# Expert weights reloaded in rank order and split in the expert stage; block weights folded into the normalisation

**Profiler page.** One profiled execution on the slowest core, in us unless ns is written; L12 is line 12 of the kernel. 1 busy time (PEld: TensorE's weight loads), 2 busy tenths in 40 slices (PEclk: granted clock), 3 DMA queues, 4 the chain that ended last, 5 costly groups with the idle time before them and its releaser, 6 DMA issues. The chain is left out here.

```text
span 1019.2 us, 26724 instructions
## 1 busy us (share of the span) xinstructions
PE 747.9 (73%) x9768; PEld 633.7 (62%) x9769; DVE 707.1 (69%) x1640; ACT 469.1 (46%) x720; POOL 373.1 (37%) x324
## 2 busy tenths in 40 slices
PE   1487765787777777763424999999999999999930
PEld 1254534565555665543413989889898989898930
DVE  5389967999999999987795454454444544454538
ACT  1567735867777777744501333233333333333400
POOL 0212204756666566654301233233333333333310
PEclk9999986989999999965555999999999999999975
DMA  9568863322222222201200111111111111111139
GB/s 302 193 230 291 292 208 90 77 55 62 61 63 55 61 55 60 57 6 70 97 0 27 34 47 48 40 48 38 46 39 41 48 40 42 41 51 39 33 129 366
DMA packets 114078, 91.20 MB, mean 89 GB/s; under 512 B 57485, under 2 KB 103567, under 8 KB 114032
## 3 DMA queue, kind: packets, MB, share of 16 engines
q1 hardware_dynamic: 107216, 72.91, 23.4%
q0 software_dynamic: 6816, 17.71, 5.3%
HBM read 60.96 MB, written 30.54 MB: 90 GB/s over the span
## 5 line engine op out<-in xcount | busy, mean ns | idle before, releaser
L1395 ACT ACTIVATE phase_region<-bank,zero,s_pre 128x512 f32<-128x512 f32 x142 | 110.3, 777 | 259.1 <-PE bank L1337 259.1
L1337 PE MATMUL bank<-phase_region,expert_weights 128*128 128x128 f16 x3408 | 205.3, 220 | 1.8 <-ACT phase_region L1389 1.8
L1359 PE MATMUL bank<-expert_weights,phase_region 128*128 x1704 | 205.4, 279 | 0.4
L1337 PEld LDWEIGHTS bank<-phase_region,expert_weights 128*128 x3408 | 199.0, 98 | 4.3 <-issue 2.2
L1359 PEld LDWEIGHTS bank<-expert_weights,phase_region 128*128 128x128 f16 x1704 | 167.1, 100 | 23.5 <-issue 1.1
L1289 POOL DMA_INDIRECT expert_out<-beside_region,attn_weights x71 | 71.9, 1013 | 268.2 <-DVE beside_region L1406 256.7
L1418 DVE TENSOR_SCALAR phase_region<-phase_region,s_hid 128x512 f16<-128x512 f32 x142 | 69.0, 486 | 135.5 <-ACT phase_region L1395 135.2
L723 POOL TENSOR_TENSOR phase_region<-phase_region 128x1024 f16<-128x1024 f32 x64 | 136.4, 2131 | 7.3 <-issue 7.3
L1420 DVE SCALAR_TENSOR_TENSOR phase_region<-phase_region,s_hid 128x512 f16<-128x512 f32 x142 | 106.6, 751 | 5.1
L885 PE MATMUL bank<-phase_region 128*128 128x128 f16 x512 | 78.0, 234 | 31.1 <-ACT beside_region L836 29.0
L824 ACT ACTIVATE phase_region<-bank,pbias,s_attn 128x512 f32<-128x512 f32 x128 | 97.3, 761 | 3.4 <-POOL phase_region L723 2.4
(11 more groups left out here) (175 smaller groups left out, 1097.6 us busy)
## 6 DMA issues: line engine op xcount, KB each, us to landing
expert_weights<-in_L_ffn_w_dram SPq DMA_DIRECT2D x16, 1024.0 KB, 6.4
qk_split<-beside_region SPq DMA_DIRECT2D x64, 128.0 KB
phase_region<-qk_split SPq DMA_DIRECT2D x64, 128.0 KB, 2.3
expert_weights<-expert_out SPq DMA_DIRECT2D x8, 1024.0 KB, 13.4
v_split<-beside_region SPq DMA_DIRECT2D x8, 544.0 KB, 4.6
beside_region<-v_split SPq DMA_DIRECT2D x64, 68.0 KB, 2.3
expert_weights<-in_ctx_dram SPq DMA_DIRECT2D x4, 1024.0 KB, 10.8
residual<-in_x_dram SPq DMA_DIRECT2D x4, 1024.0 KB, 11.8
```

The costliest lines, as they stand in the source:

```text
L1337: last = nc.tensor.matmul(psb[tile.par * NQ + q][:, (f % SQ) * SLOTS:(f % SQ + 1) * SLOTS], w1_tile(e, a, c, f), xT[:, tile.par, 2 * s + c ...
L1359: last = nc.tensor.matmul(psb[4 + tile.par][:, 0:E], hid[:, tile.par, s, f, :], w2_tile(e, a, f), start=(n == 0), stop=(n == len(OUTPUT_TE ...
L1395: nc.scalar.activation(gel[:, q], psb[tile.par * NQ + q][:, :], ACT.Gelu, bias=zero1[:, :], scale=s_pre[:, :]).then_inc(gel_done, 1)
```

**Timings so far.**

| what | value |
|---|---|
| median of 3 runs | 1021.23 us (1017.46 to 1022.64) |
| profiled execution | 1020.95 us, span 1019.2 us, mean granted clock 0.888 |
| busy over the span | PE 747.9, DVE 707.1, ACT 469.1, POOL 373.1 us |
| attention, stretch 300 to 350 us | PE 36.26, DVE 50.00, ACT 36.04, POOL 30.95 us busy of 50 |
| gate and routing, stretch 500 to 550 us | PE 14.19, DVE 41.37, ACT 6.51, POOL 3.43 us busy of 50 |

**Computes.**

```
x   = x + xattn(layernorm(x), ctx, ctx)      # x, ctx: (32, 128, 256) f32, 16 heads of 16
        # blocks of 64 queries and keys; every (query block, key block) pair has
        # a softmax of its own, and pairs are summed with their count per block
h   = layernorm(x)                           # 4096 tokens of 256
p   = softmax(h @ gate_w)                    # 8 experts, the two best, renormalised
out = sum over the two best of  w_e * (gelu(h @ w1[e]) @ w2[e])   # w1 (8,256,1024), w2 (8,1024,256)
x   = x + out
```

**Modification.**

- The pieces of expert weights are no longer split in the attention units. The first loads stay (they give the largest value), and the weights are loaded a second time from memory, expert by expert.
- In routing, experts are ranked by their number of tiles, most first, and tiles are laid out in that order. Loads of ranks 0 and 1 start as soon as the ranks are known, the others in the expert stage; each rank has 8 chunks of 128x512.
- ScalarE makes rank 0's high halves in the routing stage, VectorE its low halves at the start of the expert stage. From then on each tile carries one chunk of the next rank (two in the first tile) on ScalarE and VectorE, up to tile 54.
- In the normalisation of attention, the multiplication of the reciprocals by the block weights goes; the product with the reciprocals becomes one operation per key block that multiplies by the block weight and the reciprocal.

```diff
@@ -78,7 +78,10 @@
     counts = key_block_counts(S // BLK)
     PIECE = F
     NPIECE = 2 * NX * EC
-    EXPERT_BYTES = 2 * 2 * EC * PIECE
+    RANK_PIECES = 2 * EC
+    EXPERT_BYTES = 2 * 2 * RANK_PIECES * PIECE
+    HPC = PIECE // 2
+    CHUNKS = 2 * RANK_PIECES
     P_SHIFT = 12
     assert NT * SLOTS >= 2 * T + NX * (SLOTS - 1) - (SLOTS - 1)
 
@@ -739,25 +737,15 @@
                     if step == 0:
                         dve.wait_ge(pv_done, u + 1)
                         nc.vector.reciprocal(r, po[:, :, :, D]).then_inc(dchain, 1)
-                    elif step == 1:
-                        dve.wait_ge(dchain, u * 2 + 1)
-                        nc.vector.tensor_tensor(r, r, wcoef[:, :].unsqueeze(1).broadcast_to([P, HH, 2]), ALU.mult)\
-                            .then_inc(dchain, 1)
                     else:
-                        dve.wait_ge(dchain, u * 2 + 2)
+                        dve.wait_ge(dchain, u + 1)
                         if un.o >= 1:
                             dve.wait_ge(normed, u)
-                        nc.vector.tensor_tensor(t, po[:, :, :, 0:D], r.unsqueeze(3).broadcast_to([P, HH, 2, D]),
-                                                ALU.mult).then_inc(weighed, 1)
-
-                def weights_lo(un):
-
-                    dve.wait_ge(wp_hi, un.u + 1)
-                    nc.vector.scalar_tensor_tensor(
-                        WS[:, bass.ds(un.b * (2 * PIECE) + (PIECE + un.h * HPC), HPC)],
-                        WSF[:, bass.ds(un.b * PIECE + (PIECE + un.h * HPC), HPC)], wsc[:, bass.ds(un.b, 1)],
-                        WS[:, bass.ds(un.b * (2 * PIECE) + un.h * HPC, HPC)], ALU.mult, ALU.subtract)\
-                        .then_inc(wp_split, 1)
+                        for k in range(2):
+                            last = nc.vector.scalar_tensor_tensor(t[:, :, k, :], po[:, :, k, 0:D], wcoef[:, k:k + 1],
+                                                                  r[:, :, k:k + 1].broadcast_to([P, HH, D]),
+                                                                  ALU.mult, ALU.mult)
+                        last.then_inc(weighed, 1)
 
                 def maximum(un, n):
                     dve.wait_ge(scores, un.u * 2 + (n + 1))
@@ -803,8 +789,6 @@
                         if ob_of.o >= 2:
                             dve.wait_ge(o_proj, ob_of.b)
                         nc.vector.tensor_copy(oT[:, 0].rearrange("p c n -> p (c n)"), psb[OT][:, 0:E]).then_inc(o_hi, 1)
-                    if un.next(-1).exists():
-                        weights_lo(un.next(-1))
                     if un.h == 0 and ob_of.exists():
                         dve.wait_ge(o_hi, ob_of.b + 1)
                         nc.vector.tensor_tensor(oT[:, 1].rearrange("p c n -> p (c n)"), psb[OT][:, 0:E],
@@ -841,12 +825,6 @@
                         if pr.o >= 2:
                             act.wait_ge(pv_done, pr.u - 1)
                         nc.scalar.activation(ph[:, pr.h, 0], prob[pr.h], ACT.Copy).then_inc(p_hi, 1)
-                    if un.exists():
-                        if un.o >= 2:
-                            act.wait_ge(wp_split, un.b * 2 - 1)
-                        nc.scalar.activation(WS[:, bass.ds(un.b * (2 * PIECE) + un.h * HPC, HPC)],
-                                             WSF[:, bass.ds(un.b * PIECE + (PIECE + un.h * HPC), HPC)], ACT.Copy,
-                                             scale=wsc[:, bass.ds(un.b, 1)]).then_inc(wp_hi, 1)
 
                 units(act, body)
 
@@ -1118,8 +1101,45 @@
         UP = 8
         EXPO = 127 + 9 - UP
 
-        (rchain, c_mm, rank_mm, list_set, list_mm, exped) = sems(
-            "rchain", "c_mm", "rank_mm", "list_set", "list_mm", "exped")
+        (rchain, c_mm, rank_mm, list_set, list_mm, exped, ranked, w_in, wp_hi, wp_split) = sems(
+            "rchain", "c_mm", "rank_mm", "list_set", "list_mm", "exped", "ranked", "w_in", "wp_hi", "wp_split")
+
+        def f32_chunk(rank, k):
+
+            at = (NX - 1) * RANK_PIECES if isinstance(rank, int) and rank == 0 else rank * RANK_PIECES
+            return WSF[:, bass.ds(at * PIECE + ((k // 2 + 1) * PIECE + k % 2 * HPC), HPC)]
+
+        def f16_chunk(rank, k, s):
+            return WS[:, bass.ds(rank * (RANK_PIECES * 2 * PIECE) + (k // 2 * 2 * PIECE + s * PIECE + k % 2 * HPC), HPC)]
+
+        def chunk_scale(k):
+            m = W1 if k < CHUNKS // 2 else W2
+            return sc[:, m:m + 1]
+
+        def weights_hi(act, rank, k):
+            if k == 0:
+                act.wait_ge(w_in, rank * 32 + 32)
+            if not isinstance(rank, int) or rank > 0:
+                act.wait_ge(wp_split, rank * CHUNKS + (k // 2 * 2 - 1))
+            nc.scalar.activation(f16_chunk(rank, k, 0), f32_chunk(rank, k), ACT.Copy, scale=chunk_scale(k))\
+                .then_inc(wp_hi, 1)
+
+        def weights_lo(dve, rank, k):
+            dve.wait_ge(wp_hi, rank * CHUNKS + (k + 1))
+            nc.vector.scalar_tensor_tensor(f16_chunk(rank, k, 1), f32_chunk(rank, k), chunk_scale(k),
+                                           f16_chunk(rank, k, 0), ALU.mult, ALU.subtract).then_inc(wp_split, 1)
+
+        def load_rank(sp, rank):
+
+            if rank >= 1:
+                sp.wait_ge(w_in, rank * 32)
+            if rank == NX - 1:
+                sp.wait_ge(wp_split, CHUNKS)
+            e = sp.value_load(rank_expert[0:1, rank:rank + 1], min_val=0, max_val=NX - 1)
+            at = ((NX - 1 if rank == 0 else rank) * RANK_PIECES + 1) * PIECE
+            for m, w in enumerate((w1, w2)):
+                sp.dma_start(WSF[:, at + m * EC * PIECE:at + (m + 1) * EC * PIECE].rearrange("p (c n) -> p c n", n=w.shape[2]),
+                             w[bass.ds(e, 1)].rearrange("a (c p) n -> p (a c) n", p=P)).then_inc(w_in, 16)
         with nc.Block() as block:
             @block.vector
             def _(dve):
@@ -1156,9 +1176,19 @@
                 link(nc.vector.tensor_scalar(nti, psb[1][:, 0:NX], float(SLOTS - 1), None, ALU.add))
                 link(nc.vector.tensor_scalar(nti, nti, int(math.log2(SLOTS)), None, ALU.logical_shift_right))
                 link(nc.vector.tensor_copy(ntf, nti))
-                link(nc.vector.tensor_tensor_scan(ncum, ntf, ntf, 0.0, ALU.add, ALU.bypass))
-                link(nc.vector.tensor_tensor(first_slot, ncum, ntf, ALU.subtract))
-                link(nc.vector.tensor_scalar(first_slot, first_slot, float(SLOTS), None, ALU.mult))
+                link(nc.vector.scalar_tensor_tensor(key, ntf, float(NX), iota8, ALU.mult, ALU.subtract))
+                link(nc.vector.tensor_tensor(ahead[:, 0], key.unsqueeze(1).broadcast_to([P, NX, NX]),
+                                             key.unsqueeze(2).broadcast_to([P, NX, NX]), ALU.is_gt))
+                link(nc.vector.tensor_tensor(ahead[:, 1], ahead[:, 0], ntf.unsqueeze(1).broadcast_to([P, NX, NX]), ALU.mult))
+                link(nc.vector.tensor_reduce(rank_first.rearrange("p a e -> p (a e)"),
+                                             ahead.rearrange("p a e f -> p (a e) f"), AX.X, ALU.add))
+                nc.vector.tensor_scalar(first_slot, rank_first[:, 1], float(SLOTS), None, ALU.mult)
+                link(nc.vector.tensor_tensor(holder, rank_first[:, 0].unsqueeze(1).broadcast_to([P, NX, NX]),
+                                             iota8.unsqueeze(2).broadcast_to([P, NX, NX]), ALU.is_equal))
+                nc.vector.tensor_tensor(end_unit, rank_first[:, 1], ntf, ALU.add)
+                link(nc.vector.tensor_tensor(holder, holder, iota8.unsqueeze(1).broadcast_to([P, NX, NX]), ALU.mult))
+                link(nc.vector.tensor_reduce(rank_id, holder, AX.X, ALU.add))
+                nc.vector.tensor_copy(rank_expert[0:1, :], rank_id[0:1, :]).then_inc(ranked, 1)
                 link(nc.vector.tensor_tensor(place.rearrange("p (b n) -> p b n", n=NX),
                                              psb[0][:, 0:B * NX].rearrange("p (b n) -> p b n", n=NX),
                                              first_slot.unsqueeze(1).broadcast_to([P, B, NX]), ALU.add))
@@ -1181,7 +1211,7 @@
                                                        2.0 ** (b % HB - UP), ALU.is_equal, ALU.mult)
                     last.then_inc(list_set, 1)
 
-                link(nc.vector.tensor_tensor(cmp_, ncum.unsqueeze(1).broadcast_to([P, NT, NX]),
+                link(nc.vector.tensor_tensor(cmp_, end_unit.unsqueeze(1).broadcast_to([P, NT, NX]),
                                              iotile.unsqueeze(2).broadcast_to([P, NT, NX]), ALU.is_le))
                 link(nc.vector.tensor_reduce(et, cmp_, AX.X, ALU.add))
                 link(nc.vector.tensor_scalar(tmap[0:1, 0:NT], et[0:1, :], float(NX - 1), float(EXPERT_BYTES), ALU.min, ALU.mult))
@@ -1201,6 +1231,14 @@
             def _(act):
                 act.wait_ge(rchain, 1)
                 nc.scalar.activation(ew[:, 1, :], ew[:, 0, :], ACT.Exp, bias=zero1[:, :], scale=s_gate[:, :]).then_inc(exped, 1)
+                for k in range(CHUNKS):
```

(79 more changed lines are left out.)

**Estimate beforehand.** VectorE was taken to bound attention at 4.44 us a unit, then TensorE at 3.7; 43 us saved there, less about 1.5 us for routing and perhaps as much for the first tiles, gave 981 us, between 958 and 1003.

**After the run.** Change in run time: -6.0%.

The changed kernel takes 959.42 us, the median of 4 runs (958.9 to 959.83), against 1021.53 us before. The ratio is 0.9399, 95% interval 0.9372 to 0.9425: 6 per cent faster. The profiled execution took 959.83 us, with a span of 958.1 us.

A forecast was written before the change was run, and what follows sets the result against it.

The forecast's parts named there:

- the 43 counted: Attention stage: 43 us of saving counted out of 47 us, the first and last units being bound by loads and latency.
- the 3 counted: Routing and first tiles: about 1.5 us for sorting the experts, and perhaps as much again for the first expert's low halves.
- VectorE sets the pace of attention, and the weight operation is most of what it loses: Attention: VectorE, busy all 50 us, falls from 4.44 to about 2.4 us a unit, 1.61 us of it the weight's low half.
- The product with the block weights gives 0.67 us a unit: Attention normalisation: dropping VectorE's separate multiplication by the block weights saves 0.67 us a unit.
- TensorE is the next limit, 3.2 us of work and 0.5 us of waiting, 3.7 us a unit: Attention after the change: TensorE's 3.2 us of work plus 0.5 us waiting for ScalarE's maxima copy makes 3.7 us a unit.
- Of the 47 us that 0.74 us in each of 64 units gives, 4 taken off for the first and last units: Attention: 0.74 us saved in each of 64 units is 47 us, of which 43 counted; end units bound by loads and latency.
- The moved split of the weights fits into the gaps of the expert stage: Expert stage: one chunk a tile, 0.75 us on VectorE and about that on ScalarE, fits waits of 1.8 and 3.7 us.
- The case in which the moved work lengthens each tile by 1.5 us: Expert stage: chunks miss the gaps, 56 tiles add 84 us against 43 saved, about 1062 us; chance of slower 0.04.
- Routing costs about 1.5 us: Routing: sorting the experts adds some five linked operations of 0.17 us and a little latency, about 1.5 us.
- The first tiles cost as much again: Start of the expert stage: the first expert's low halves may cost about 1.5 us before the first tiles.
- ScalarE's relief: Attention: ScalarE loses a weight piece as well; no size was given.

**Why the prediction came out as it did.**

The main cause: in each of the 64 attention units VectorE no longer makes the low half of an expert weight piece, an operation with two inputs in SBUF that has to wait whenever GpSimd's 2.1 us subtraction of the probabilities is under way. The line of that operation in the kernel before, with its least, median and longest ns:

```profile
L756 DVE SCALAR_TENSOR_TENSOR expert_weights<-expert_weights,weight_scales x64: 741/752/2684, 168.2 to 447.1; - x48, 128x512 f16<-128x512 f32 x16
```

Of the 64, 30 began while the subtraction ran and took 1.46 to 2.68 us; the other 34 took 0.74 or 0.75 us. One such operation (on half the partitions) put back per unit into the changed kernel, with nothing of ScalarE's work, took it from 959.4 to 1031.2 us; the same operation at the same place with its first input read from PSUM took it to 971.3 us only. So about 60 of the 72 us are the wait for GpSimd and what it sets off, and 12 are the 0.75 us of work. The time predicted was 981 us, the range 958 to 1003; the measured 959.4 us lies in it, but only 1.4 us above its lower end, and that in part by luck: the gain in attention was 23 us larger than the 43 counted, and routing and the first tile took back 3 us more than the 3 counted, without which the time would have lain below the range.

- **VectorE sets the pace of attention, and the weight operation is most of what it loses: right.** In a stretch of 50 us in attention it was busy for all 50.00 us before and for 39.56 after. Its own need came out at 2.67 us a unit and not at 2.4; nothing rests on that, as TensorE is the next limit.
- **The product with the block weights gives 0.67 us a unit: wrong as a gain.** With that product put back alone into the changed kernel the time was 959.0 us, and with the fold alone in the kernel before it was 1024.1 us against 1020.5. The product takes 0.15 to 0.17 us where GpSimd does not work; the rest of the 0.67 us was a wait for GpSimd, and without the product it falls on the next operation in the list, which went from 168 to 634 ns.
- **TensorE is the next limit, 3.2 us of work and 0.5 us of waiting, 3.7 us a unit: right in kind, the work mis-sized.** After the change a unit of attention is 3.38 us (4.42 before): 42.76/50 of it, 2.89 us, is TensorE's work, and its wait for ScalarE's copy of the maxima is 26.3 us over some 56 units, 0.47 us as forecast. The step that failed took TensorE's 3.2 us over unchanged, though they had been read at a mean granted clock of 0.93; the clock is 1.00 after. 64 x (3.7 - 3.38) = 20 us is nearly all of the 21.6 us between forecast and measurement. By estimate, 3.2 us at a clock of 0.93 are 3.0 us at 1.00, so the clock accounts for most of the step's error and not for all of it. Windows of the kernel before show what the mean hid (from:to, length, then busy us and number of instructions of PE, PEld, DVE, ACT and POOL, granted clock, share of the DMA engines, GB/s):

```profile
300.00:306.00 6.00, 3.62 (x63) 2.66 (x61) 6.00 (x16) 3.91 (x7) 4.53 (x4) 1.00 0.35 80
306.00:307.40 1.40, 1.40 (x19) 1.22 (x17) 1.40 (x1) 1.37 (x3) 1.09 (x1) 0.55 0.00 0
307.40:309.00 1.60, 1.60 (x30) 1.38 (x29) 1.60 (x5) 1.36 (x3) 0.00 (x0) 0.50 0.09 20
```

The clock there is 1.00 (2.4 GHz) until 306 us and 0.50 (1.2 GHz) in 307.4 to 309. TensorE had stood for 1.19 us shortly before, up to 303.95 us, waiting for GpSimd's subtraction, and such waits come to 24.2 us between 200 and 400 us; after the change there are next to none, and in every stretch of attention looked at between 200 and 370 us the clock is 1.00. The better clock thus comes with what the freed VectorE brings, and the prediction left it out. That the waits lower the clock is read from this going together; no run changed one alone.

- **Of the 47 us that 0.74 us in each of 64 units gives, 4 taken off for the first and last units: not lost.** GpSimd's last subtraction in attention began 66.3 us earlier than before, as much as the units alone give (1.04 us in each of some 64).
- **The moved split of the weights fits into the gaps of the expert stage: right.** From the first product with w1 to the last with w2 it was 424.3 us before and 423.9 after, with 748 and 718 ns of new work in most tiles. The case in which the moved work lengthens each tile by 1.5 us, 84 us in all, did not come.
- **Routing costs about 1.5 us: right,** 1.6 us measured. **The first tiles cost as much again: too little and for another reason.** From the first gather to the first product it was 4.3 us longer. The first expert's low halves were done 2.7 us before the first transposes of gathered rows; TensorE waited for those rows, 11.8 us where it had waited 7.6, because the first gather's rows came 7.3 us after its start and not 3.1. A reload of expert weights issued just ahead of that gather is the likely reason; no run tested it.
- **ScalarE's relief** was named and not counted; with its part put back alone the kernel took 964.0 us, some 5 us more than without.

The sum as measured: 66 us gained in attention, 1.6 lost in routing, 4.3 at the first tile, which leaves the 60 to 61 us of the profiles.

The Trainium skill, "SBUF — State Buffer", section "Who interferes with whom", says that a VectorE instruction with two SBUF inputs contends with a GpSimd instruction that reads SBUF, and that one with at most one SBUF input outside the two-port modes does not. The Trainium skill, on the same page, section "SBUF: two separate sides", says that whichever of the two starts first gets the shared ports for the whole instruction and the other fully blocks. The runs agree: 756 or 757 ns every time with one input from PSUM, up to 2717 ns with two from SBUF, and those that began during GpSimd's subtraction ended 0.55 us after it. The Trainium skill, "SBUF — State Buffer", section "Who interferes with whom", also says that tensor_scalar, where its operands meet the conditions, can enter a mode that uses the shared ports; here the small tensor_scalar that negates the score maxima took on the wait, 634 ns for 168.

**What to carry to other kernels.**

Where an operation on VectorE lasts much longer than its shape explains, look for a long GpSimd operation across it: the excess can be a wait, as it was here, and taking away one waiting operation pays only if the next in the list does not inherit it. Take away, or move to a stage in which GpSimd only issues gathers, the long operation with two SBUF inputs, or read one input from PSUM. When the next limit of a stage is TensorE, do not take its work over unchanged from a trace with a mean clock below 1.00: such a mean can be a mixture of two clocks, and here the better one came back when the waits went.

**What was not expected of the hardware.**

- A wait for GpSimd passes to whichever operation of the list is next in its way: the product with the block weights at 0.66 us before, the tensor_scalar that negates the score maxima at 0.63 us with that product gone, and with the weights moved away that product takes 0.21 us.
- An operation of 0.75 us that hardly collides itself (3 of 64 times) came with 51 us (1010.8 against 959.4 us) where it stood ahead of the product that GpSimd waits for, and one of the same length, with an input from PSUM, with 12 us where it stood late in VectorE's list.
- Waits of TensorE come with a lower clock as well: in the kernels whose value products wait for GpSimd the 50 us stretches between 200 and 350 us, all in attention, have a mean granted clock of 0.89 to 0.97, in those where they hardly do 1.00, and TensorE's work was 3.2 us a unit before and 2.9 us after.
